# Windowed attention outputs computed feature by feature, and gate and up products as three rounded products

### What does this kernel compute?

```python
# heads 16, head width 64, window 32, hidden width 341
def local_attention(q, k, v):            # every window of 32 queries sees its own and the preceding window
    sim = einsum('bhwie,bhwje->bhwij', bq, bk2) * 8.0
    sim = where(mask, -big, sim)
    attn = softmax(sim, -1)
    return einsum('bhwij,bhwje->bhwie', attn, bv2)

def attn_layer(x, Wqkv, qs, ksc, Wo):
    q, k, v = split(x @ Wqkv)            # q, k: l2norm, scale, rotary with position scale
    return merge_heads(local_attention(q, k, v)) @ Wo

def ffn_layer(x, g, bln, W1, b1, W2, b2):
    xn = (x - mu) / sqrt(var + 1e-05) * g + bln
    a, gate = split(xn @ W1 + b1)
    return a * gelu(gate) @ W2 + b2

for i in range(6):
    x = attn_layer(shift_tokens(x), ...) + x
    x = ffn_layer(shift_tokens(x), ...) + x
```

### What does the change do?

Outputs: VectorE now sums the exponentials of a pair, takes the reciprocal and multiplies the exponentials by it in place (`normalise_p`) before they are transposed. `values` exchanges its operands: the values (64 columns) are the loaded weights and the transposed probabilities (32 columns) stream, so that the result stands in `ov_psum` feature by feature; it is copied from there to `oT`, and `t_o` and the column of ones are gone. The order within a slot changes on TensorE, ScalarE and VectorE. Several tiles now share memory (`pe_` is `pr`, `pT` lies in `xn`).

Gate and up: the normalised rows and `w_1` are each split into a rounded high part and a low part, both float32r, and every f32 product becomes three float32r products. GpSimd splits `w_1` once a layer and makes the rows' low part once a sequence; ScalarE writes the normalised rows twice.

```diff
         w_hi = sb(part, "w_hi", [128, 3 * INNER], F32R)
         w_lo = sb(part, "w_lo", [128, 3 * INNER], F32R)
         w_o = sb(part, "w_o", [128, INNER // 128, D])
-        w_1 = sb(part, "w_1", [128, 2 * FF])
+        w_1 = sb(part, "w_1", [128, 2 * FF], F32R)
+        w1_low = sb(part, "w1_low", [128, 2 * FF], F32R)
+        w1_stage = sb(part, "w1_stage", [128, 2 * FF - S])
+        f_high = sb(part, "f_high", [128, S], F32R)
+        f_low = sb(part, "f_low", [128, S], F32R)
         w_2 = sb(part, "w_2", [128, 3, D])
         vec = sb(part, "vec", [128, NVEC])
...
-        pe_ = sb(part, "pe_", [128, HALF, 2 * WIN])
-        pT = sb(part, "pT", [128, 4, 128])
-        o_t = sb(part, "o_t", [128, 2, 4, WD])
+        pr = ln_sq[:, 1, :].rearrange("p (h d) -> p h d", h=HALF)
+        pe_ = pr
+        pT = xn[:, 7, :].rearrange("p (i t) -> p i t", i=4)
         oT = sb(part, "oT", [128, 2, 4, 128])
-        v_in = sb(part, "v_in", [128, 2, T, HALF, WD + 1])
-        v_sh = sb(part, "v_sh", [128, 2, T, HALF, WD + 1])
+        v_in = sb(part, "v_in", [128, 2, T, HALF, WD])
+        v_sh = sb(part, "v_sh", [128, 2, T, HALF, WD])
         mx = sb(part, "mx", [128, HALF])
-        rden = sb(part, "rden", [128, 2, 4])
+        den = sb(part, "den", [128, HALF])
+        rden = sb(part, "rden", [128, HALF])
 
         kept = v_in[:, :, :, :, :].rearrange("p a j h d -> p (a j h d)")[:, 0:B * S].rearrange("p (b s) -> p b s", b=B)
         raw = xn[:, 0:4, :].rearrange("p (k q) t -> p k q t", k=2)
         sq = ln_std[:, :, :]
         rnb = norms[:, 0:4 * S].rearrange("p (k q t) -> p k q t", k=2, q=2)
-        log_ss, root, root_sq = (norms[:, 4 * S + 256 * i:4 * S + 256 * i + 256] for i in range(3))
+        log_ss, root = (norms[:, 4 * S + 256 * i:4 * S + 256 * i + 256] for i in range(2))
+        root_sq = log_ss
+        W1_PARTS = ((0, S, flat(stage[:, :, :])), (S, 2 * FF, w1_stage[:, :]))
         f_x, f_root = (ln_x[:, i, :] for i in range(2))
         f_c, f_v = (ln_c[:, i, :] for i in range(2))
-        f_sq, f_xn = (ln_sq[:, i, :] for i in range(2))
+        f_sq = ln_sq[:, 0, :]
         gel = xn[:, 4:7, :]
         tables_n = swapped[:, 0, :, :].rearrange("p q t -> p (q t)").rearrange("p (j f d) -> p j f d", j=T, f=4)
...
 
+        def by_x(ap):
+            return ap.rearrange("p (x jj) t -> p x (jj t)", x=2)
...
@@ -1136,6 +1149,22 @@
                     pool.wait_ge(xs_parts_ready, (l * B + b) * 2 + 2)
                     alone(pool)
 
+                def split_w1(l):
+                    pool.wait_ge(w1_in, l * 32 + 32)
+                    alone(pool)
+                    for lo, hi, home in W1_PARTS:
+                        pool.tensor_copy(w_1[:, lo:hi], home).then_inc(w1_hi_ready, 1)
+                    pool.wait_ge(w1_hi_ready, l * 2 + 2)
+                    alone(pool)
+                    for lo, hi, home in W1_PARTS:
+                        pool.tensor_tensor(w1_low[:, lo:hi], home, w_1[:, lo:hi], ALU.subtract).then_inc(w1_ready, 1)
+
+                def low_rows(f):
+                    pool.wait_ge(fx_ready, f + 1)
+                    pool.wait_ge(xn_ready, f + 1)
+                    alone(pool)
+                    pool.tensor_tensor(f_low[:, :], f_root, f_high[:, :], ALU.subtract).then_inc(flow_ready, 1)
+
                 def normalise_rows(f):
                     pool.wait_ge(fr_ready, f + 1)
                     pool.wait_ge(fsq_ready, f + 1)
@@ -1151,6 +1180,11 @@
                         sine_tables(l)
                         if span is HEAD:
                             split_chunk(l, 5)
+                    b = span.batch(s, 5)
+                    if b is not None:
+                        if s < U and b % B == 0 and span.live(0):
+                            split_w1(l)
+                        low_rows(l * B + b)
                     if s % PAIRS == 3 and span.live(s) and span.live(s + 5):
...
                 def copy_ot(l, n):
-                    act.wait_ge(ot_done, l * U + n + 1)
-                    act.activation(flat(oT[:, n % 2, :, :]), t_psum[:, :], ACT.Copy).then_inc(ot_read, 1)
+                    act.wait_ge(pv_done, l * U + n + 1)
+                    act.activation(by_x(oT[:, n % 2, :, :]), ov_psum[:, :, 0:256], ACT.Copy).then_inc(ot_read, 1)
 
...
                     alone(act)
-                    act.activation(f_xn, f_c, ACT.Identity, bias=vec[:, 1:2], scale=vec[:, 0:1]).then_inc(xn_ready, 1)
+                    act.activation(f_root, f_c, ACT.Identity, bias=vec[:, 1:2], scale=vec[:, 0:1]).then_inc(fx_ready, 1)
+                    act.activation(f_high[:, :], f_c, ACT.Identity, bias=vec[:, 1:2], scale=vec[:, 0:1]).then_inc(xn_ready, 1)
 
...
                             copy_values(0, 0)
+                    if span.live(s - 4) and burst is None:
+                        copy_ot(l, s - 4)
                     for c in range(3):
                         b = span.batch(s, 5 + c)
                         if b is not None:
                             keep_gate(l, b, c)
-                    if span.live(s - 3) and burst is None:
+                    late = any(span.batch(s, k) is not None for k in (9, 10, 11))
+                    if span.live(s - 3) and burst is None and not late:
                         copy_pt(l, s - 3)
                     if burst is not None:
                         if span.live(s):
@@ -1288,10 +1326,10 @@
                     if span.live(s) and burst is None:
                         root_of(l, s, 0)
                         root_of(l, s, 1)
-                    if span.live(s - 4) and burst is None:
-                        copy_ot(l, s - 4)
                     if span.live(s) and burst is None:
                         root_of(l, s, 2)
+                    if span.live(s - 3) and late:
+                        copy_pt(l, s - 3)
                     if s % PAIRS == 1 and span.live(s) and span.live(s + 7):
...
                     if span.live(n - 4):
-                        pe.wait_ge(o_ready, l * U + n - 3)
+                        pe.wait_ge(ot_read, l * U + n - 3)
                     else:
                         since(pe, rnx_ready, n)
...
                 def t_p(l, n, span):
-                    pe.wait_ge(exp_ready, l * U + n + 1)
+                    pe.wait_ge(even_ready, l * U + n + 1)
                     if span.live(n + 3):
                         pe.wait_ge(v_read, l * U + n + 4)
                     else:
-                        pe.wait_ge(ot_read, l * U + n - 1)
+                        pe.wait_ge(pt_read, l * U + n)
                     for i in range(4):
                         ins = nc.tensor.transpose(t_psum[:, 128 * i:128 * i + 128], flat(pe_[:, 2 * i:2 * i + 2, :]), ident[:, :])
                     ins.then_inc(pt_done, 1)
@@ -1415,30 +1451,22 @@
                     hp = n % PAIRS
                     hf = hp // 4
                     pe.wait_ge(pt_read, l * U + n + 1)
+                    since(pe, ot_read, l * U + n)
                     if span.live(n + 3):
                         pe.wait_ge(rnx_ready, l * U + n + 4)
                     if n % 4 == 0:
                         pe.wait_ge(vb_in[hf], (l * B + n // PAIRS + 1) * VB_IN)
                     alone(pe)
-                    for x in range(2):
-                        r = slice(64 * x, 64 * x + 64)
-                        for jj in range(2):
-                            for par in range(2):
-                                for c in range(4):
-                                    at, v_of = (WD + 1) * (2 * jj + par), (v_sh, v_in)[c % 2]
-                                    ins = nc.tensor.matmul(ov_psum[32 * c:32 * c + 32, x, at:at + WD + 1],
-                                                           pT[r, 2 * par + jj, 32 * c:32 * c + 32],
+                    for jj in range(2):
+                        for c in range(4):
+                            at, v_of = 128 * jj + 32 * c, (v_sh, v_in)[c % 2]
+                            for x in range(2):
+                                r = slice(64 * x, 64 * x + 64)
+                                for par in range(2):
+                                    ins = nc.tensor.matmul(ov_psum[64 * par:64 * par + 64, x, at:at + 32],
                                                            v_of[r, hf, 2 * jj + c // 2, 2 * (hp % 4) + par, :],
-                                                           start=True, stop=True)
+                                                           pT[r, 2 * par + jj, 32 * c:32 * c + 32], start=True, stop=True)
                     ins.then_inc(pv_done, 1)
-
-                def t_o(l, n, span):
-                    pe.wait_ge(o_ready, l * U + n + 1)
-                    pe.wait_ge(pt_read, span.count(l, n + 1))
-                    for i in range(4):
-                        x, jj = i // 2, i % 2
-                        ins = nc.tensor.transpose(t_psum[:, 128 * i:128 * i + 128], flat(o_t[:, x, 2 * jj:2 * jj + 2, :]), ident[:, :])
```

(118 more changed lines are left out.)

### Where does the old version spend its time?

The page is one execution under the profiler, slowest core; times in us unless marked ns, Lnnn a source line. Parts: engine busy times, 40 slices in busy tenths (PEclk is TensorE's granted clock), DMA queues, the critical chain, the costliest instruction groups (busy, mean ns, idle before and its releaser), DMA issues.

```text
span 3984.3 us, 166527 instructions
## 1 busy us (share of the span) xinstructions
PE 3702.1 (93%) x68864; PEld 2421.5 (61%) x68864; DVE 2896.7 (73%) x4240; ACT 2819.8 (71%) x4583; POOL 2597.3 (65%) x1946
## 2 busy tenths in 40 slices
PE   6998968999999999999999999999999999999997
PEld 2444425666666666666666666666666666666664
DVE  5666636777777777777778778777677777777875
ACT  3666646777777777777777777777677777777774
POOL 3212117777787777777777877777767777767672
PEclk7999978999999999999999999999999999999998
DMA  0000015555555555555555555555555555555553
GB/s 31 2 3 3 3 46 172 168 162 152 165 169 157 166 155 158 156 163 168 155 162 154 169 159 166 158 157 171 150 165 157 159 156 172 161 156 169 155 153 102
DMA packets 371436, 548.41 MB, mean 138 GB/s; under 512 B 57697, under 2 KB 268257, under 8 KB 370273
## 3 DMA queue, kind: packets, MB, share of 16 engines
q1 hardware_dynamic: 370272, 537.37, 47.1%
q10 hardware_dynamic: 384, 0.00, 0.0%
HBM read 21.50 MB, written 4.19 MB: 6 GB/s over the span
## 4 chain that ended last, share of the span: by engine, by line
PE 52%; DVE 10%; ACT 7%; issue 5%; DMA 5%; SPq 4%; POOL 2%; DVEq 0%; POOLq 0%; ACTq 0%
PE s_psum L1399 7%; PE ov_psum L1429 5%; PE ow_psum L1452 5%; PE ov_psum L1378 5%; PE t_psum L1440 4%; DVE qk_t L1594 3%; PE qk_psum L1491 3%; PE t_psum L1411 3%; SPq L998 3%; PE qk_psum L1502 3%; PE qk_psum L1343 2%; PE qk_psum L1345 2%; PE qk_psum L1344 2%; PE s_psum L1481 2%; DMA swapped<-xn 2%
## 5 line engine op out<-in xcount | busy, mean ns | idle before, releaser
L1117 POOL TENSOR_TENSOR swapped<-swapped,rope 128x512 f32<-128x512 f32 x768 | 1129.4, 1491 | 833.0 <-DMA swapped<-xn 822.7
L1594 DVE SCALAR_TENSOR_TENSOR qk_t<-norms,z 128x1024 f32<-128x1024 f32 x384 | 600.1, 1563 | 15.7 <-DMA norms<-rnx 10.9
L1213 ACT ACTIVATE v_in<-t_psum 128x512 f32<-128x512 f32 x384 | 229.0, 596 | 457.9 <-PE t_psum L1367 457.2
L1125 POOL TENSOR_TENSOR z<-z,swapped 128x512 f32<-128x512 f32 x384 | 547.3, 1425 | 0.0
L1123 POOL TENSOR_TENSOR z<-z,swapped 128x512 f32<-128x512 f32 x384 | 543.9, 1416 | 0.0
L1601 DVE TENSOR_REDUCE mx<-s_psum 128x8 f32<-128x512 f32 x384 | 265.7, 692 | 369.5 <-PE s_psum L1399 369.5
L1579 DVE TENSOR_TENSOR z<-qk_psum,rope 128x1024 f32<-128x1024 f32 x384 | 466.4, 1215 | 2.6 <-ACT xn L1178 2.3
L1429 PEld LDWEIGHTS ov_psum<-v_sh,pT 64*32 64x32 f32 x12288 | 323.8, 106 | 195.9 <-issue 195.7
L1178 ACT ACTIVATE xn<-qk_psum 128x1024 f32<-128x1024 f32 x384 | 392.0, 1021 | 67.3 <-PE qk_psum L1345 62.7
L1183 ACT ACTIVATE ln_std<-xn 128x1024 f32<-128x1024 f32 x384 | 407.3, 1061 | 12.2
L1429 PE MATMUL ov_psum<-v_sh,pT 64*32 64x65 f32 x12288 | 382.3, 220 | 35.1 <-DMA v_sh<-v_in 15.5
(11 more groups left out here) (158 smaller groups left out, 8158.6 us busy)
## 6 DMA issues: line engine op xcount, KB each, us to landing
swapped<-xn SPq DMA_DIRECT2D x768, 256.0 KB
norms<-rnx SPq DMA_DIRECT2D x1536, 128.0 KB
v_sh<-v_in SPq DMA_DIRECT2D x384, 195.0 KB, 3.0
v_sh<-v_in SPq DMA_DIRECT2D x288, 65.0 KB, 3.5
stage<-in_w_qkv SPq DMA_DIRECT2D x68, 128.0 KB
ln_x<-xres SPq DMA_DIRECT2D x48, 128.0 KB
ln_x<-xres SPq DMA_DIRECT2D x48, 127.8 KB
w_o<-in_w_o SPq DMA_DIRECT2D x12, 256.0 KB, 3.1
```

Of the source, the lines that this page charges most:

```text
L1117: pool.tensor_tensor(x, x, rope[:, q, 1, :], ALU.mult).then_inc(other_ready, 1)
L1125: pool.tensor_tensor(z[:, k, 1, :], z[:, k, 1, :], swapped[:, k, 1, :], ALU.add).then_inc(z_ready, 1)
L1594: dve.scalar_tensor_tensor(qk_t[:, k, :, WIN:WIN + S], rnb[:, k, :, :], RN_CLAMP, z[:, k, :, :], ALU.max, ALU.mult).then_inc(qk_ready, 1)
```

### What were the times without the change?

| | before |
|---|---|
| median of 3 runs | 4001.16 us |
| lowest, highest | 3990.89, 4007.61 us |
| profiled execution's own time | 3986.07 us |
| span of its profile | 3984.3 us |
| PE busy | 3702.1 us (93%) |
| PEld busy | 2421.5 us (61%) |
| DVE busy | 2896.7 us (73%) |
| ACT busy | 2819.8 us (71%) |
| POOL busy | 2597.3 us (65%) |

### Did it help?

| | before | after |
|---|---|---|
| median | 4004.39 us (4 runs) | 4591.31 us (4 runs) |
| lowest, highest | 3990.89, 4010.72 | 4585.20, 4595.05 |
| span of the profile | 3984.3 us | 4582.6 us |
| mean granted TensorE clock | 0.971 | 0.906 |

The account below looks back on a forecast made before the run. The prediction took TensorE to bound the kernel in the six layers. It summed 223 + 30 + 45 - 90 - 15 = 193 us off 4001, giving 3808 us, with a range of 3700 to 3950.

Parts of the forecast that it names:

- more work for GpSimd and ScalarE: Extra work on these two engines, counted against the gain without its own figure, within 90 us taken back.
- lump of 90 us: Taken back for VectorE's new sum in 384 slots, more GpSimd and ScalarE work, and feed-forward slots where VectorE or ScalarE binds.
- 0.58 us of a slot, nearly all of it on the path: Removing the second transposition's four TensorE instructions saves 0.58 us in each of 384 slots, 223 us.
- VectorE may bind once TensorE is shorter: In slots with feed-forward steps VectorE or ScalarE may become the limit; counted within the 90 us taken back.
- should shrink too: The 60.1 us wait of `sum_squares` for divided outputs shrinks by 30 us, a copy replacing reciprocal and multiplication.
- nearly even, 15 us more: The exchanged `values`, 1.00 us a slot before, halves its moving columns but doubles weight loads: 15 us more.
- The other way in which the forecast could have failed: Weight loads bind `values`, taking 1.8 us instead of 1.00: 307 us over 384 slots, ending near 4020 us.
- Three rounded products for one f32 product, 45 us saved: A 512-column product falls from 0.87 to 0.63 us on TensorE: 66 us over six layers, 48 sequences, 45 counted.

### Why was the prediction wrong?

It forecast 3808 us (3700 to 3950) and faster; the kernel took 4591 us, 14.7% more than before. The main cause is a wait that the forecast's sum did not hold: TensorE, before its gate products, stands still for GpSimd's low part of the normalised rows, 383.4 us in 47 waits, and in the rest of the slot behind such a wait it ran at a mean granted clock of 0.62, which cost some 150 us more.

- **The failed step: "more work for GpSimd and ScalarE", inside a lump of 90 us taken back.** The forecast put a wait of TensorE for that work at nothing. The new subtraction was costed as work, and as work it is small: 1.26 us a sequence on an engine busy 65% of the span. What costs is its place. GpSimd runs about a slot behind TensorE, not for want of time but because each rotation waits for a DMA of the rows that TensorE has just projected; this did no harm as long as its results were used two slots later (in the kernel before, VectorE waited 2.0 us in all for rotated rows). The subtraction stands behind the rotation of the slot before and is needed at the start of the next, so TensorE has to wait until GpSimd has caught up. In one instance the rotation began 8.9 us after the projection of its pair, GpSimd having sat idle 4.26 us for the DMA; the subtraction's inputs were ready at 2142.0, it began at 2148.2, and TensorE had stood for 7.2 us. With only the gate and up products changed to rounded ones and the outputs as before, the wait is 378.2 us and the kernel took 4460 us, 11.5% over before. With the whole change, and only this subtraction moved to VectorE, the kernel took 4265 us instead of 4591. The place is therefore shown to be the cause of 326 us of the 587 (314, if each kernel is taken against the before that ran beside it); in that kernel 104 us of waits ahead of the gate products were left, 57.7 of them for the split of `w_1`, still on GpSimd.
- **The clock was not in the forecast.** The mean granted clock fell from 0.971 to 0.906. In the rest of the slot behind a wait TensorE needed 9.27 us, the mean of 46 waits, for what it did in 5.99 in the next slot, with a granted clock of 0.62 against 1.00. At 3.3 us each that is some 150 us; with the wait itself, some 530 of the 587 us by the trace. With only the gate and up products changed the same sum is 378 us of wait and 106 behind it, 484, against a measured loss of 468.
- **"0.58 us of a slot, nearly all of it on the path": the chain of waits was read as if taking a step away would shorten it by that step.** With nothing but the second transposition left out of the kernel before, it took 3956 us: 50 us came off, not 223 (some 105, if a wait that this kernel makes itself is added back). The transpositions partly filled time in which TensorE would have waited anyway: the same kernel waits 57.6 us for ScalarE's squares, where before waited 31.6, and 40 us, which before did not, for VectorE ahead of `up` and `down`. They also took less than 0.58 us: at full clock the next instruction in before starts 0.44 to 0.60 us after the first of the four, 0.49 in the most frequent case.
- **"VectorE may bind once TensorE is shorter": right in kind, too small in size.** With the outputs computed feature by feature and the gate and up products left as they were, the kernel took 4139 us, 3.6% over before, where the forecast had it well below. Taking VectorE's sum of the exponentials, the reciprocal and the multiplication out of that kernel brought it to 3989 us, and TensorE's wait for the VectorE instruction that writes `qk_t` from 121.6 to 20.1 us. Of the 532 us that VectorE was busy longer in the kernel with them, 260 were the sum and 284 instructions that had grown longer. In the whole change the multiplication takes a mean of 977 ns, where the old one from PSUM took 692 (minimum 691 in both), and the instruction that writes `qk_t` went from 1563 to 1818 ns. Both read two SBUF tiles, and they are longer only beside GpSimd: in after the 114 multiplications during which it had nothing under way took 691 to 695 ns, the 270 others 1098 on average, and the 68 instructions for `qk_t` without GpSimd beside them 1207 to 1226. The Trainium skill, "SBUF — State Buffer", section "Who interferes with whom", says that a VectorE instruction with two SBUF inputs contends with a GpSimd instruction that reads SBUF; the trace agrees: the multiplication of a PSUM tile had a maximum of 694 ns, though 377 of its 384 fell beside a busy GpSimd, the one of an SBUF tile 1841.
- **The wait of `sum_squares` for the outputs "should shrink too", by 30 us: the other way round.** It waited 92.3 us before, 60.1 of them for the divided outputs, and 130.6 us after, 122.4 of them for the copy to `oT`. A copy on ScalarE, queued behind the squares, releases `ov_psum` later than VectorE's two instructions did.
- **The exchanged `values` "nearly even, 15 us more": too small, but of little weight.** From its start to the next instruction TensorE needs 1.07 us at full clock where it needed 0.94, so about 50 us over 384 slots. The mean weight load grew from 106 to 146 ns for twice the columns. The Trainium skill, "TensorE: Matmul & The Clock Gate", section "LDWEIGHTS (loading the stationary operand)", has the load's time follow the column count; the trace agrees in direction. The other way in which the forecast could have failed, weight loads that bring it to 1.8 us, did not occur.
- **Three rounded products for one f32 product, 45 us saved: about right.** At full clock a gate product of 512 columns went from 0.96 to 0.81 us start to start, two `up` products with 128 weight columns from 1.79 to 1.50, and the `up` product with 85 from 0.86 to 0.76, so about 40 us for 288 of them. It is no use where they wait for 383.

What stays open: how the 150 us of the outputs part divide between VectorE's three instructions and their interference with GpSimd, as the 260 and 284 us are time of VectorE and not of the kernel, and how much of the change would remain if the low rows were ready without any wait. Neither was tried, nor were the tiles that share memory, which both parts keep, measured by themselves.

### What carries over to other kernels?

In a pipeline over several in-order engines, ask of every new instruction not only how long it is, but what stands ahead of it in its queue and how soon its result is needed. An engine at 65% may run a whole stage late by design, and a 1.3 us helper at the wrong place turns that lateness into a wait for the bottleneck, once per use, with the clock's recovery on top. And test what a removed step is worth by removing it alone: 0.58 us a slot on the chain of waits, 223 us in all, was worth 50 us, or some 105 with a wait added back that its removal brought in.

### What did the runs show of the hardware that was not expected?

- 64 pairs of weight load and f32 matmul instruction on 64x64 quadrants with 32 moving columns took 1.07 us from their start to the next instruction's (16.7 ns a pair); on 64x32 tiles with 65 moving columns 64 pairs took 0.94 us (14.6 ns). Halving the moving columns while the weight columns doubled bought nothing.
- A stand of 7.2 us was followed by a mean granted clock of 0.67 over the next 8.6 us, and 2.6 us were lost there; over 46 such stands, 8.2 us long on average, the clock behind them was 0.62 and the loss 3.3 us. Over whole kernels the mean granted clock was 0.971 before, 0.956 with the outputs part alone, 0.917 with the gate and up part alone and 0.906 with both.
- A VectorE multiplication 128x512 of SBUF tiles ranged from 691 to 1841 ns beside GpSimd, the same size out of PSUM from 691 to 694 ns. With GpSimd idle the first took 691 to 695 ns.
